# Masks, keys and adapter additions take other places in a gated cross-attention kernel

**Profile.** The page is one execution under the profiler, slowest core; times in us unless marked ns, Lnnn a source line. Parts: engine busy times, 40 slices in busy tenths (PEclk is TensorE's granted clock), DMA queues, the critical chain, the costliest instruction groups (busy, mean ns, idle before and its releaser), DMA issues.

```text
span 92.2 us, 1067 instructions; the slowest of 8 cores (89.7 to 92.2 us)
## 1 busy us (share of the span) xinstructions
PE 85.4 (93%) x364; PEld 38.8 (42%) x368; DVE 51.2 (56%) x102; ACT 32.8 (36%) x53; POOL 44.9 (49%) x55
## 2 busy tenths in 40 slices
PE   3999699999999999999999999999999499999980
PEld 2434598394343234222432333223443235545760
DVE  2157722194000065946989998999999990320330
ACT  5011832103552790379027911691000445052000
POOL 3032661733199952094910990099951598441000
PEclk9999999999999888888999999999999999999999
DMA  1989999989999999999309300000000000203041
GB/s 16 277 204 395 345 370 243 168 293 394 298 323 327 313 338 370 327 313 313 139 0 320 146 0 0 4 0 0 4 0 0 0 0 0 110 4 118 3 171 57
DMA packets 4214, 15.45 MB, mean 167 GB/s; under 512 B 488, under 2 KB 1000, under 8 KB 2928
## 3 DMA queue, kind: packets, MB, share of 16 engines
q0 software_dynamic: 1184, 8.41, 27.1%
q1 hardware_dynamic: 2880, 6.88, 24.8%
q10 hardware_dynamic: 144, 0.08, 0.4%
HBM read 14.32 MB, written 1.05 MB: 167 GB/s over the span
## 4 chain that ended last, share of the span: by engine, by line
PE 75%; DVE 13%; issue 5%; ACT 2%; POOL 1%; DVEq 0%
PE bank L504 17%; PE bank L672 15%; PE bank L595 8%; PE bank L529 5%; DVE adapter L429 5%; PE bank L498 4%; PE bank L523 4%; PE bank L578 4%; PE bank L586 4%; PE bank L543 4%; PE bank L492 4%; PE bank L555 3%; PE bank L569 2%; DVE z_wide L416 2%; PE bank L622 1%
## 5 line engine op out<-in xcount | busy, mean ns | idle before, releaser
L221 POOL TENSOR_TENSOR adapter<-adapter 128x512 f32<-128x512 f32 x14 | 18.3, 1342 | 13.7 <-DVE adapter L429 12.4
L384 DVE TRANSPOSE_TENSOR_REDUCE block_max<-bank 128x16 f32<-128x512 f32 x16 | 10.0, 684 | 14.8 <-PE bank L529 14.8
L504 PE MATMUL bank<-xt,wq_raw 128*128 128x512 f32 (+1 forms) x40 | 16.4, 543 | 0.8 <-ACT xt L288 0.8
L578 PE MATMUL bank<-wp_raw,o_sb 128*128 128x512 f32 x32 | 14.9, 602 | 0.0
L672 PE MATMUL bank<-adapter,xt 128*128 128x512 f32 (+1 forms) x40 | 14.5, 509 | 0.0
L201 POOL DMA_INDIRECT adapter<-in_L_ffn_W,w_index x8 | 7.6, 951 | 7.4 <-DMA adapter<-in_L_ffn_W,w_index 3.8
L429 DVE SCALAR_TENSOR_TENSOR adapter<-adapter,mix 128x1024 f32<-128x1024 f32 x7 | 10.6, 1508 | 0.3
L504 PEld LDWEIGHTS bank<-xt,wq_raw 128*128 128x128 f32 x40 | 7.3, 198 | 7.5 <-issue 7.1
L309 ACT ACTIVATE probs<-bank 128x512 f32<-128x512 f32 x16 | 8.3, 603 | 4.5 <-PE bank L543 4.5
L283 ACT ACTIVATE xn<-x_sb,shift,rstd 128x512 f32<-128x512 f32 x6 | 4.9, 814 | 13.6 <-POOL shift L210 13.5
L207 POOL TENSOR_TENSOR rstd<-var_eps,minus_half 128x1 f32<-128x1 f32 x8 | 4.4, 552 | 10.9 <-DVE var_eps L369 10.8
(11 more groups left out here) (61 smaller groups left out, 90.2 us busy)
## 6 DMA issues: line engine op xcount, KB each, us to landing
x_sb<-in_x SPq DMA_DIRECT2D x4, 256.0 KB, 5.4
wq_raw<-in_wq SPq DMA_DIRECT2D x4, 256.0 KB, 9.9
wv_raw<-in_wv SPq DMA_DIRECT2D x1, 1024.0 KB, 10.0
wp_raw<-in_wproj SPq DMA_DIRECT2D x1, 1024.0 KB, 10.7
wk_raw<-in_wk SPq DMA_DIRECT2D x1, 768.0 KB, 7.9
out<-x_sb SPq DMA_DIRECT2D x3, 256.0 KB, 2.0
ctx_t<-in_context SPq DMA_DIRECT2D x1, 256.0 KB, 6.3
wk_raw<-in_wk SPq DMA_DIRECT2D x1, 256.0 KB, 6.5
```

What stands on the lines that cost most here:

```text
L221: nc.gpsimd.tensor_tensor(w_mixed[:, columns], adapter[k][:, columns], w_mixed[:, columns], ALU.add).then_inc(mixed_p, 1)
L384: last = nc.vector.tensor_reduce(block_max[i][:, h, 0:TB], S[h][:].rearrange("p (b t) -> p b t", t=B32), AXIS.X, ALU.max, apply_transpose= ...
L504: last = mm(dst, wq_raw[:, (g * KB + k) * P:(g * KB + k + 1) * P], xt[:, k, tokens], start=(k == 0), stop=(k == KB - 1))
L578: last = mm(PROJ[t][:], o_sb[:, g, tile(t)], wp_raw[:, g, :], start=(g == 0), stop=(g == GROUPS - 1))
```

**Starting point.**

| what | value |
|---|---|
| time, median of 3 runs | 94.22 us (93.37 to 94.27) |
| profiled execution, time | 94.02 us |
| its span on the slowest core (core 2) | 92.2 us, granted clock 0.969 |
| the other cores' spans | 89.7 to 91.8 us; core 0: 90.2 us, clock 1.000 |
| TensorE busy on core 2 | 85.4 us (93%) |
| VectorE busy | 51.2 us (56%) |
| ScalarE, GpSimd busy | 32.8 us (36%), 44.9 us (49%) |
| VectorE's adapter additions, line 429 | 7, together 10.6 us, mean 1508 ns |
| chain that ended last, by engine | PE 75%, DVE 13%, issue 5%, ACT 2%, POOL 1% |

**Computes.**

```python
x = x + tanh(g_xattn) * attention(layernorm(x))      # 16 heads, 128 keys, boolean mask, softmax1
x = x + tanh(g_ffn) * adapters(layernorm(x))         # sum over 8 picked adapters

def attention(x):
    q = x @ Wq;  k, v = split(context @ Wkv)
    attn = where(mask, -max, q @ k.T * scale)
    return softmax1(attn) @ v @ Wproj + bproj        # softmax over the keys and one extra zero
def adapters(x):                                     # W is 32 x 512 x 512, 8 ids
    return einsum('k,kod,bsd->bso', weights, W[ids], x) + einsum('k,ko->o', weights, b[ids])
```

**Patch.** The mask's load moves behind that of x tile 0, and ScalarE turns the mask into bf16 in place of GpSimd. Two tiles' transposes, the first keys and their copies use other banks, so that group 0's masks can stand behind the transposes of tile 1. The keys of group 1 stand ahead of group 0's scores. VectorE's additions of adapters move forward, GpSimd's turns become four, and the loads of adapters 6 and 7 move behind its first two turns.

```diff
+        XT = [O, Z, TR, O]
-        ADDED_AFTER = ((), (1,), (2, 3), (4, 5))
-        ADDED_BEFORE_X1 = ((6, 7), (), (), ())
-        TURNS = ((1, (1, 2)), (3, (3, 4)), (5, (5, 6, 7)))
+        ADDED_AFTER = ((1,), (2,), (3, 4), (5,))
+        ADDED_BEFORE_X1 = ((6,), (), (7,), ())
+        TURNS = ((1, (1,)), (2, (2, 3)), (4, (4, 5)), (5, (6, 7)))
...
                 sp.dma_start(x_sb[:, t, :], x_v[:, t, :]).then_inc(x_in[t], 16)
+                if t == 0:
+                    sp.dma_start(mask_u8[:], mask).then_inc(mask_in, 16)
...
             sp.dma_start(wk_raw[:, group(0)], wk[:, group(0)]).then_inc(wk0_in, 16)
-            sp.dma_start(mask_u8[:], mask).then_inc(mask_in, 16)
...
-            pool.wait_ge(mask_in, 16)
-            nc.gpsimd.tensor_scalar(mask_bf[:], mask_u8[:], 1.0, 0.0, ALU.mult, ALU.add).then_inc(mask_ready, 1)
...
-            load_adapter(6)
             for turn, (done, adapters) in enumerate(TURNS):
                 pool.wait_ge(mixed_v, done)
                 for k in adapters:
                     add_adapter(k)
-                if turn == 0:
-                    load_adapter(7)
+                if turn < 2:
+                    load_adapter(6 + turn)
...
-                nc.scalar.copy(xt[:, :, tile(t)], four(S[t])).then_inc(xt_ready, 1)
+                nc.scalar.copy(xt[:, :, tile(t)], four(XT[t])).then_inc(xt_ready, 1)
...
             act.dma_start(pack[:], packed).then_inc(packed_in, 16)
+            act.wait_ge(mask_in, 16)
+            nc.scalar.copy(mask_bf[:], mask_u8[:]).then_inc(mask_ready, 1)
...
-            nc.vector.tensor_copy(k_sb[:, 0, :], O[:, 0:M]).then_inc(k0_ready, 1)
+            nc.vector.tensor_copy(k_sb[:, 0, :], Z[:, 0:M]).then_inc(k0_ready, 1)
...
             def values():
                 pe.wait_ge(wv_in, 16)
-                pe.wait_ge(k0_ready, 1)
+                pe.wait_ge(xt_ready, T)
...
-                transpose_rows(t, S[t]).then_inc(xt_mm, 1)
+                if t == 3:
+                    pe.wait_ge(xt_ready, 1)
+                transpose_rows(t, XT[t]).then_inc(xt_mm, 1)
...
             transpose_x(0)
             transpose_x(1)
+            masks(0, range(HG))
             pe.wait_ge(wq_in[0], 16)
             pe.wait_ge(xt_ready, 2)
             queries(0, QB[:, 0:HALF], half(0)).then_inc(q0_mm, 1)
...
-            keys((0,), O).then_inc(k0_mm, 1)
+            keys((0,), Z[:, 0:M]).then_inc(k0_mm, 1)
             pe.wait_ge(xt_ready, T)
             queries(0, TR[:, 0:HALF], half(1)).then_inc(q0_mm, 1)
-            masks(0, range(HG))
+            pe.wait_ge(wk_in, 16)
+            pe.wait_ge(k0_ready, 1)
+            keys((1,), Z[:, 0:M])
             scores(0)
-            pe.wait_ge(wk_in, 16)
-            keys(range(1, GROUPS), Z).then_inc(k_mm, 1)
+            keys((2, 3), Z[:, M:(GROUPS - 1) * M]).then_inc(k_mm, 1)
```

**After the run.** Slower: a run takes 1.5% more time than it did.

| | before | after |
|---|---|---|
| median of 10 runs each | 93.92 us | 94.84 us |
| range | 92.65 to 94.80 | 93.28 to 96.66 |
| ratio, 95% interval | | 1.0148 (1.0079 to 1.0217) |
| profiled execution: time / longest core span | 94.02 / 92.2 us | 95.61 / 93.8 us |

A forecast was written before the change was run, and what follows sets the result against it. TensorE was taken to bound most of the span, VectorE one stretch. Sum -1.3 us on the slowest core, -0.5 at full clock; the slowest gives up part of its lead: 94.2 - 1.2 = 93.0 us, range 92.2 to 94.1.

The forecast's parts named there:

- the price of that addition: Group 1: adding adapter 1 ahead of maxima costs 1.27 us, 0.8 us lost at full clock, about nothing on core 2.
- The start: Up to group 0's maxima: masks fill TensorE's wait for transposed tiles, keys take their place; 0, plus or minus 0.2 us.
- The end: Ahead of the first x1, behind the projection: one addition fewer lets TensorE gain its wait of 1.33 us.
- The strongest way to slower: Every core: late addition costs 0.8 us, x tiles 0.4 more, adapter 7 too late; 95.3 us; slower by over 1% 0.07.

The follow-up runs named there:

- the start alone: Kernel before with only the mask's load, ScalarE's mask copy, banks, masks and group 1's keys changed: 93.24 us beside 92.53.
- the end alone: Kernel before with only adapter 6 added ahead of the first x1 and adapter 7 ahead of the third: 90.86 us beside 92.32, ratio 0.9863.

**Why the prediction was wrong.**

Forecast were 93.0 us and 1.2 us less than before; measured were 94.84 us beside 93.92, a ratio of 1.0148 (1.0079 to 1.0217).

**The main cause.** VectorE's addition of adapter 1, moved ahead of the maxima of group 1, meets GpSimd's additions of the projection bias to x tiles 2 and 3. It then takes up to 3.89 us in place of 1.28, and TensorE waits up to 3.35 us for the maxima. With that addition alone moved early in the old kernel, the time rose by 3.56% (2.57 to 4.55), in part through TensorE's clock (below). With the changed kernel's bias additions moved away from it, the addition took 1.28 or 1.29 us on all eight cores and the ratio to the old kernel was 0.9993 (0.9943 to 1.0043). With the middle (VectorE's additions in the groups, GpSimd's turns, two loads) as before and the rest changed, the kernel was faster: 0.9816 (0.9753 to 0.9878).

**The step that failed: the price of that addition, and on which core it is paid.** The prediction charged (10.6 - 4.26)/5 = 1.27 us for it, 0.8 us of that lost at full clock, and said that the slowest core would lose about nothing, as TensorE held it. The mean came from additions with GpSimd idle beside them; the two in the same profile that had GpSimd beside them took 4.26 us together. Where GpSimd stood at that moment was readable too. The timeline of core 0 of the kernel before:

```profile
31.05 2.50 POOL L225 TENSOR_TENSOR x_sb<-bias_p,x_sb 128x512 f32<-128x512 f32 x2
```

These are the bias additions, up to 33.55 us, and the prediction itself let the early addition start at 31.94. The 0.8 us came out right (0.73 us) only on the cores where GpSimd was done. Nor did the low clock, which was to hide the loss on the slowest core, stay where it was: it was granted at 0.81 from some 29 to 44 us on cores 2 and 3 of the profiled execution before, and at 1.00 there on the same cores after. Which core is late is decided in each execution by the landing of adapter 0, which the load ahead of the bias additions waits for: that load went out at 24.24 us on core 2 after and at 27.00 to 27.61 us on cores 0, 1 and 3. The time is that of the slowest core, so the collision sets it although three of the eight cores do not have it at all.

**What the prediction did not have: the clock.** On cores 0 and 1 the granted clock fell to 0.50 (1.2 GHz) during or after waits of 2.98 and 3.35 us. On core 1 the stretch from group 1's maxima transpose to group 2's took 11.63 us, and 9.25 us on core 2 of the same execution at full clock, so 2.4 us more. Cores 3 and 5, with waits of 1.87 and 2.81 us, kept the full clock there. With the middle as before, no core of the profiled execution was granted less than 0.999 on average. With the addition of adapter 1 alone moved early, the slowest core of each of the six executions had a mean clock of 0.963 to 0.982, and the cores at 0.996 or more took at most 91.4 to 92.9 us, beside 90.0 to 90.5 for the slowest core of the kernel before at full clock. On the slowest core of its profiled execution the wait cost 3.50 us and the clock behind it 1.73. But a core nearly as slow there had lost its clock in another place, behind a wait of 2.47 us for the weights of its first queries, so how much of the 3.56% in all is the collision's clock is not shown.

**The start came out about as forecast.** It was called worth 0, plus or minus 0.2 us. The masks do fill TensorE's wait for the transposed tiles, and TensorE then waits 0.70 us for group 0's maxima, which VectorE now ends last. The stretch was 0.2 us shorter and the next one 0.2 us longer (14.36 beside 14.17 us), and the start alone showed no difference in time: its two lower executions took 92.25 and 92.31 us, the five lower ones of the kernel before 92.02 to 92.68. The scores did not start 0.15 us later: they began 6.41 us behind the first queries (16.50 - 10.09 on core 2), and 6.43 before (17.04 - 10.61 on core 0).

**The end was right.** It was called worth TensorE's wait of 1.33 us ahead of the first transpose of x1, because TensorE's projections then bound it. That stretch went from 17.28 to 15.94 us, 1.34 less, on both cores compared; the end alone took 90.86 us beside 92.32 (ratio 0.9863, interval 0.9666 to 1.0061, which by itself does not exclude no gain).

**Small terms.** Groups 2 and 3 took 0.14 and 0.34 us more at full clock. In group 3 the scores end at 50.94 us on core 2, but the maxima start at 51.50, behind two additions and a division: the additions of adapters 3 and 4 took 2.86 us there and not 2.68, with an indirect DMA of GpSimd beside them. These were not tested by themselves.

**The strongest way to slower** was told as 0.8 us on every core, late x tiles and a late adapter 7, giving 95.3 us. The time came near, but by another way: the product with the mixed weight did not wait for adapter 7, and a delay of the first queries by some 0.2 us in the mean is not clear of the spread between cores.

**What to carry to other kernels.**

Before an operation of VectorE with two inputs in SBUF is moved, look at what GpSimd runs at the new place, on the latest core and not only on the one shown, and price it by the rows where both engines work. A GpSimd operation that waits for a DMA has no fixed place: its collisions come and go from core to core, and the slowest core sets the time. When additions are moved, the thresholds by which the other engine takes its turns move with them; with only one of the two put back, two new collisions appeared.

**What the runs showed of the hardware.**

A VectorE addition with two SBUF inputs stands still while a two-input addition of GpSimd runs beside it. In the place that this change chose, it stood still for two of them in a row. On core 1 after, GpSimd ends at 31.64 + 2.50 = 34.14 us and VectorE at 31.34 + 3.89 = 35.23, 1.09 us later. On core 5 the rows read 31.48 + 2.51 = 33.99 and 31.71 + 3.37 = 35.08, again 1.09, and so on cores 0 and 3; with the early addition alone core 7 has 34.43 and 35.52, again 1.09. GpSimd's pair takes its usual 2.49 to 2.52 us each time, so there all of the cost falls on VectorE.

It is not so everywhere. With VectorE's additions put back and GpSimd's turns left as changed, the two engines each waited for one operation of the other. On core 4, with the shortest, median and longest duration in ns:

```profile
L223 POOL TENSOR_TENSOR adapter<-adapter x2: 1279/1768/2257, 46.8 to 48.1; 128x512 f32<-128x512 f32 x2
L430 DVE SCALAR_TENSOR_TENSOR adapter<-adapter,mix x2: 1276/1803/2330, 45.5 to 46.9; 128x1024 f32<-128x1024 f32 x2
```

GpSimd's first addition runs from 46.82 to 48.10 us in its usual time, VectorE's second one ends at 45.46 + 3.72 = 49.18 us, 1.08 us behind it, and GpSimd's second one, begun at 48.10, takes 2.26 us in place of 1.28. Here VectorE came in between two additions of GpSimd, and each engine lost some 1 us. Why it did not come in between the two bias additions is not shown. The maxima, which read a PSUM bank, took 2.50 or 2.51 us with GpSimd's additions beside them or without.

The Trainium skill, "SBUF — State Buffer", section "Who interferes with whom", states this case: a VectorE instruction with two SBUF inputs contends with a GpSimd instruction that reads SBUF, and one with at most one, outside VectorE's two-port modes, does not; the trace agrees. The same section says that the order of issue decides which of the two blocks. The rows of core 4 above agree with this. By the rows of core 1 the addition began 0.30 us before GpSimd's and was still the one that waited; GpSimd's indirect DMA (30.66 to 31.61) was under way at its start, and no run here separates the two.

TensorE's clock fell to the 1.2 GHz level during or behind waits of 2.98 and 3.35 us (the change) and 3.50 us (the early addition alone), and stayed at 2.4 GHz behind 2.81 us (the change) and 2.88 us (the early addition alone). But it also fell behind a wait of 2.47 us, that for the weights of the first queries on core 5 with the early addition alone, so the length of the wait does not decide by itself. In each case it had been at 2.4 GHz before the wait. That an addition of another engine can cost TensorE its clock as well was not expected. The clock can be low with no such wait too: on cores 2 and 3 before it was granted at 0.81 from some 29 to 44 us while TensorE worked on, and what caused this is not shown.
